# Counting and sorting edges in one pass: batches of eight chunks, one-hots in a ring of sixteen

## The chip, the cores and the metric

The kernel runs on one core of one Trainium2 chip. The metric is the device time of one execution in microseconds (us), the median of several runs. A difference of 0.2% (5.8 us) is about what these measurements can tell.

## What is computed

12500 nodes with 256 features, 200000 edges sorted by destination. A graph layer adds weighted messages along the edges, a feed-forward layer with one of eight experts per node follows.

```python
def _L0_gnn_ref(x, W, edge_row, edge_col, edge_val):
    support = jnp.matmul(x, W)
    msgs = support[edge_col] * edge_val[:, None]
    out = jax.ops.segment_sum(msgs, edge_row, num_segments=N_NODES)
    return out
...
x = x + _L0_gnn_ref(_layernorm(x, axis=-1), L0_gnn_W, src, dst, edge_weight)
x = x + _L0_ffn_ref(_layernorm(x, axis=-1)[None], ...)[0]
```

In the call, src are the rows that messages are summed into, dst the rows that they are read from. The edges lie in the order of dst, so the summing side is out of order: that is what the sort is for.

## The kernel before

The work runs in stages on one core: load the edges; count; sort (with the product of the normalised x and W, called support, beside it); build messages chunk by chunk and write them to buckets in DRAM; read each bucket back and sum it; route; run the experts. The change touches the first three.

**The data.** P = 128. A chunk is CT = 14 tiles of 128 edges; there are CH = 112 chunks. A bucket is the block of 128 nodes that a message is summed into, BLOCKS = 98 of them. `key` holds each edge's bucket. A one-hot of a chunk (`ohb`, 128 x 14 x 98, f16) says for each edge which bucket it has. Messages of one chunk and bucket are packed in rows of four (K4).

**Counting** (`count_buckets`, all 112 chunks): VectorE makes the one-hot of a chunk in a ring of four (L849), TensorE forms its prefix sum over the edges in PSUM bank c mod 2 by 14 matmuls (L1506), ScalarE copies it to `upto`, which holds all chunks (L1303). For every eight chunks TensorE draws the totals (L1514) and ScalarE copies them to `tot`. In the meantime VectorE also makes the value tables `val` (L860 to L873) and `rank`, the place of an edge among those of its bucket in a chunk (L876 to L880). When all is counted, VectorE makes from `tot` the number of rows `n4`, their running sum `cumc`, the offsets `excl`, `gap` and `step_h` for all chunks at once, with two matmuls between (L884 to L898), then the overflow flag and the table `take` (L900 to L904).

**Sorting** (`sort_chunks`; ScalarE's part is `support`), seven turns of 16 chunks, two batches of HALF = 8 in each. For chunk c VectorE makes the one-hot of chunk c+1 a second time (L849), multiplies the one of c by the starts of the buckets (`prod`, L931), makes `ridge` (L936), reduces what TensorE summed for chunk c-1 (`zread`, L911), and after every fourth chunk adds `planeno` (`place_rows`, L916). In chunks 3 to 5 of a batch it takes statistics of the next group of seven x blocks (L951 to L957), and in chunk 7 the scales (`norm_scale`, L806, L808). TensorE, for chunk c: `starts(c+1)` into bank (c+1) mod 2 (L1533, L1535), `x_times_w` (L1551), `x_transpose` (L1543), the four ridge matmuls (L1574), seven sums of the product (L1582). ScalarE: copy the starts to `start_h` (L1341), copy the transposes to `xTs` (L1352), store the support block twice (L1324, L1325), normalise the next rows (L1314). After seven blocks of a batch there is no block left for its eighth chunk.

**What sets the order.** Each engine runs its program as written; semaphores join them. `starts(c+1)` waits until ScalarE has copied the starts of chunk c-1 (`b_start`). The copy of start_h for chunk c waits for the product of chunk c-2. SP issues DMAs in this order: the edges, W, x groups 0 and 1, gate weights, then 13 zero fills of `buf` (L488), 15 of `bounce` (L494, L497), and then for each group g: wait for the transposes of group g, load x group g+2 (L465), wait for its support, store it (L505). The statistics of group 2 wait for the load behind the fills.

Of the kernel before, what the change touches and what calls it, by code (L numbers as in the profile page):

```python
# [5 lines left out]
def bass_gnn_then_top1_ffn(  # L6
# [20 lines left out]
    f16 = mybir.dt.float16  # L27
    bf16 = mybir.dt.bfloat16
    ALU = mybir.AluOpType
# [3 lines left out]
    P = 128  # L33
# [77 lines left out]
    with ctx:  # L111
# [72 lines left out]
        tmp_g = sb_in(front_mid, "tmp_g", [P, TILES])  # L184
# [26 lines left out]
        same = sb_in(front, "same", [P, CH, CT], f16)  # L211
# [16 lines left out]
        planeno = sb_in(front, "planeno", [P, 4, PL])  # L228
# [78 lines left out]
        m_excl = sem("m_excl")  # L307
        m_gap = sem("m_gap")
# [4 lines left out]
        b_oh = sem("b_oh")  # L313
# [293 lines left out]
        def _(pool):  # L607
# [29 lines left out]
            count(planeno[:, :, :], [[0, 4], [1, PL]], by_row=PL)  # L637
# [146 lines left out]
        def _(dve):  # L784
# [67 lines left out]
            def count_buckets(it):  # L852
                for i in range(HALF):
                    c = it * HALF + i
                    since(dve, a_v, c - 3)
                    one_hot(c, i % 4, a_oh)
            turns(dve, 2 * SWEEPS, count_buckets)


# [5 lines left out]
            link(nc.vector.tensor_scalar(tmp_g[:, :], tmp_f[:, :], 0.0, None, ALU.is_lt))  # L865
            link(nc.vector.scalar_tensor_tensor(tmp_g[:, :], tmp_f[:, :], float(P - 1), tmp_g[:, :], ALU.is_gt, ALU.add))
            link(nc.vector.tensor_reduce(late[:, 0:1], tmp_g[:, :], AX.X, ALU.add))
# [7 lines left out]

            link(nc.vector.memset(rank[:, :, :], 1.0))  # L876
# [5 lines left out]

            dve.wait_ge(a_totread, 2 * SWEEPS)
            link(nc.vector.tensor_scalar(n4_i[:, :], tot[:, :], float(K4 - 1), None, ALU.add))  # L884
            link(nc.vector.tensor_scalar(n4_i[:, :], n4_i[:, :], 2, None, ALU.arith_shift_right))
            link(nc.vector.tensor_copy(n4[:, :], n4_i[:, :]))
            nc.vector.tensor_copy(n4_h[:, :], n4_i[:, :]).then_inc(m_n4, 1)
            link(nc.vector.tensor_tensor_scan(cumc[:, :], ones[:, 0:CH], n4[:, :], 0.0, ALU.mult, ALU.add))
            dve.wait_ge(m_excl, 1)
# [904 lines left out]
```

## Time and profile before

| | |
|---|---|
| median of 3 runs | 2924.62 us (2924.55 to 2924.89) |
| the profiled execution | 2929.55 us |
| its span, first to last instruction | 2927.7 us |
| mean granted TensorE clock | 0.939 |
| busy over the span: TensorE, VectorE, ScalarE, GpSimd | 88%, 78%, 37%, 47% |
| counting pass, VectorE | 35.9 to 129.9 us |
| value tables, rank, offsets, flags, take | 129.9 to 171.3 us |
| sort | 171.3 to 516.1 us |
| first matmul of the message stage | 528.8 us |

The profile is of one execution; its durations add up to its own 2929.55 us, and the runs stand 4.9 us lower. Shares of the whole span say little here, since the stages have different limits: the sort is an eighth of the span. The stretches have to be read one by one.

### The profile page before, as it was taken

To read this page: it belongs to the slowest core of one execution; us is meant where nothing else is said; L and a number is where in the kernel's file an instruction comes from. 1 tells how busy PE (TensorE), PEld (TensorE's weight loads), DVE (VectorE), ACT (ScalarE), POOL (GpSimd) and SP (SyncE) were. 2 spreads that over 40 slices of the span, in tenths; PEclk is the share of its full clock that TensorE was granted. 3 is DMA by queue.
4 is the path that set the end of the run, shared out by engine and by line. 5 is a ranking of instruction groups with operands and counts; after the bars stand their busy time and mean duration, and the time that the engine had idled before them with its cause. 6 is when DMAs were issued, how large, how long until landed. Compare 5 with 4: busy or idle time off the path is not lost.

```text
span 2927.7 us, 61999 instructions
## 1 busy us (share of the span) xinstructions
PE 2590.8 (88%) x18931; PEld 2308.4 (79%) x18932; DVE 2284.7 (78%) x6094; ACT 1077.7 (37%) x2261; POOL 1385.3 (47%) x1365
## 2 busy tenths in 40 slices
PE   5747777799999999979999999999997899999996
PEld 5736666688888888878888888888897788888895
DVE  6978998788888888778888888888654576766775
ACT  1224444466666666600000000000164545544552
POOL 1012222466666666655555555555367334332333
PEclk9978999899999999989999999999955999999998
DMA  9993332799999999999888888888662222221221
GB/s 315 404 355 114 113 113 101 263 356 353 363 357 358 356 358 358 348 365 338 267 267 267 266 265 261 269 265 265 223 219 76 90 80 76 74 67 34 79 74 39
DMA packets 277504, 674.18 MB, mean 230 GB/s; under 512 B 44619, under 2 KB 112860, under 8 KB 277327
## 3 DMA queue, kind: packets, MB, share of 16 engines
q0 software_dynamic: 145920, 469.77, 45.3%
q1 hardware_dynamic: 131407, 202.33, 20.0%
q8 instruction: 77, 1.26, 0.2%
q14 instruction: 100, 0.82, 0.1%
HBM read 351.44 MB, written 376.23 MB: 249 GB/s over the span
## 4 chain that ended last, share of the span: by engine, by line
PE 76%; ACT 8%; DVE 7%; issue 4%; DMA 3%; DVEq 2%; POOL 1%; ACTq 0%; SPq 0%; POOLq 0%
PE ps L1651 29%; PE ps L1619 13%; PE ps L1755 8%; PE ps L1742 6%; ACT msg L1374 5%; PE ps L1608 4%; PE ps L1551 3%; PE ps L1704 2%; PE ps L1506 2%; PE ps L1582 2%; PE ps L1597 2%; PE ps L1688 1%; DMA xin<-in_x_dram 1%; ACT h L1456 1%; ACT hT L1462 1%
## 5 line engine op out<-in xcount | busy, mean ns | idle before, releaser
L1651 PE MATMUL ps<-msg 128*128 128x256 f32 x3920 | 847.8, 380 | 15.9 <-DVE msg L1074 15.9
L1651 PEld LDWEIGHTS ps<-msg 128*128 128x128 f32 x3920 | 747.6, 191 | 115.9 <-DVE msg L1074 16.2
L701 POOL DMA_INDIRECT msg<-bounce,take_ring x490 | 489.9, 1000 | 355.9 <-issue 354.8
L683 POOL DMA_INDIRECT bounce<-msg,put x448 | 484.0, 1080 | 242.2 <-issue 134.9
L1619 PE MATMUL ps<-win,oht 128*128 128x256 f32 x3584 | 542.5, 294 | 48.8 <-ACT msg L1374 48.8
L1374 ACT ACTIVATE msg<-ps 128x512 f32<-128x512 f32 x896 | 487.1, 595 | 238.5 <-PE ps L1619 238.5
L1074 DVE TENSOR_SCALAR msg<-iota,codes,msg 128x128 f32<-128x128 f32 x1960 | 552.1, 356 | 18.6 <-DVE codes L1070 0.8
L1619 PEld LDWEIGHTS ps<-win,oht 128*128 128x128 f32 x3584 | 457.7, 190 | 94.2 <-ACT msg L1374 85.6
L1037 DVE TENSOR_SCALAR oht<-ps,iota_p 128x512 fp32r<-128x512 f32 x448 | 305.4, 745 | 117.5 <-PE ps L1608 117.5
L1295 ACT ACTIVATE sd<-ve 128x7 f32<-128x7 f32 x28 | 6.0, 214 | 884.4 <-DVE ve L802 884.4
L1755 PE MATMUL ps<-w2p,hT 128*128 128x256 f32 x2304 | 298.9, 290 | 14.4 <-DVE hT L1248 14.0
L1755 PEld LDWEIGHTS ps<-w2p,hT 128*128 128x128 f32 x2304 | 286.6, 196 | 24.1 <-DVE hT L1248 22.1
L1742 PE MATMUL ps<-fxT,w1p 128*128 128x512 f32 x1152 | 273.2, 397 | 14.7 <-issue 11.6
L775 POOL DMA_INDIRECT out_dram<-res,fidx x128 | 141.1, 1103 | 297.5 <-DVE res L1272 238.1
L664 POOL TENSOR_TENSOR sout<-swhole,sout 128x256 fp32r<-128x256 f32 x98 | 75.6, 771 | 433.3 <-ACT swhole L1325 433.3
L1742 PEld LDWEIGHTS ps<-fxT,w1p 128*128 128x128 f32 x1152 | 219.5, 192 | 61.6 <-issue 12.3
L1456 ACT ACTIVATE h<-ps,b1s 128x512 f32<-128x512 f32 x192 | 133.0, 693 | 266.9 <-PE ps L1742 211.2
L1248 DVE TENSOR_TENSOR hT<-h,hT 128x512 fp32r<-128x512 f32 x192 | 128.0, 691 | 114.0 <-ACT hT L1462 111.2
L849 DVE TENSOR_TENSOR ohb<-iota_bh,key 128x1372 f16<-128x1372 f16 x224 | 193.2, 899 | 7.1 <-PE ps L1506 4.3
L1070 DVE TENSOR_SCALAR codes<-msg,used 128x4 f32<-128x4 f32 x490 | 119.3, 243 | 63.9 <-DMA msg<-bounce,take_ring 41.7
L1462 ACT ACTIVATE hT<-ps,b1s 128x512 fp32r<-128x512 f32 x192 | 132.9, 692 | 0.0
L750 POOL DMA_INDIRECT buf<-xr,slots x98 | 96.0, 980 | 70.5 <-DVE slots L1193 45.6
(224 smaller groups left out, 3158.8 us busy)
## 6 DMA issues: line engine op xcount, KB each, us to landing
bounce<-zero SPq DMA_DIRECT2D x13, 3612.0 KB, 33.7
win<-support_dram SPq DMA_DIRECT2D x112, 256.0 KB, 5.8
support_dram<-sout SPq DMA_DIRECT2D x14, 1792.0 KB, 6.6
buf<-zero SPq DMA_DIRECT2D x13, 1280.0 KB, 14.6
fin_rows<-buf SPq DMA_DIRECT2D x32, 520.0 KB, 3.8
xin<-in_x_dram SPq DMA_DIRECT2D x13, 896.0 KB, 5.1
xr<-in_x_dram SPq DMA_DIRECT2D x13, 896.0 KB, 19.8
out_dram<-xr SPq DMA_DIRECT2D x13, 896.0 KB
```

Source lines behind the costliest of these rows:

```text
L683: pool.indirect_dma_start(out=bounce, out_offset=bass.IndirectOffsetOnAxis(ap=put[:, k, r:r + 1], axis=0), in_=msg[:, k * PL + r, :], in_o ...
L701: pool.indirect_dma_start(out=msg[:, slot, :], out_offset=None, in_=bounce, in_offset=bass.IndirectOffsetOnAxis(ap=take_ring[:, i // GB, i ...
L849: nc.vector.tensor_tensor(halved(ohb[:, r, :, :]), twice(iota_bh[:, :], BLOCKS), along(key2[:, bass.ds(c * CT, CT), :], BLOCKS), ALU.is_eq ...
L1037: nc.vector.tensor_scalar(oht[:, k % 2, q * K4:(q + 1) * K4, :].rearrange("p c m -> p (c m)"), ps[:, 1 + q, :], iota_p[:, 0:1], None, ALU. ...
L1074: done = nc.vector.tensor_scalar(oh2(slot)[:, k, :], iota_1[:, :], codes[:, i % 2, j, k:k + 1], msg[:, slot, K4 * D + K4 + k:K4 * D + K4 + ...
L1374: nc.scalar.activation(msg[:, k * PL + pair // 2, pair % 2 * 2 * D:(pair % 2 + 1) * 2 * D], ps[:, 5 + pair % 2, :], ACT.Copy).then_inc(g_m ...
L1456: nc.scalar.activation(h32[:, f % 4, :], ps[:, HB[f % 4], :], ACT.Relu, bias=b1s[:, bass.ds(e, 1), f])
L1462: nc.scalar.activation(hT[:, 0, f, :], ps[:, HB[f % 4], :], ACT.Relu, bias=b1s[:, bass.ds(e, 1), f]).then_inc(f_hs, 1)
L1619: done = nc.tensor.matmul(ps[:, 5 + pair % 2, i * D:(i + 1) * D], oht[:, k % 2, pair * 2 + i, :], win[:, k, part * D:(part + 1) * D], star ...
L1651: done = nc.tensor.matmul(ps[:, i % 2, 0:D], oh2(slot)[:, k, :], msg[:, slot, k * D:(k + 1) * D], start=j == 0 and k == 0, stop=j == BPL - ...
L1742: last = nc.tensor.matmul(ps[:, HB[f % 4], :], w1p[e][:, a, k, f * P:(f + 1) * P], fxT[:, b, k, :], start=k == 0 and a + b == 0, stop=k == ...
L1755: last = nc.tensor.matmul(ps[:, 5 + i // 2, i % 2 * D:(i % 2 + 1) * D], hT[:, a, f, i * P:(i + 1) * P], w2p[e][:, b, f, :], start=f == 0 a ...
```

## The change

The counting pass over all chunks is gone. Eight chunks are counted ahead of the sort, and each batch of the sort then counts the next batch beside its own work. `ohb` has 16 slots, `prod` is gone: the product is written over the one-hot. `upto` has 16 slots as well. Prefix sums all go to bank 0 and the starts all to bank 1. The offsets of a batch are worked out in three steps of the batch before: `count_rows` in chunk 5, `place_buckets` in chunk 6, `take_step` in chunk 7, with the matmuls `totals`, `offsets` and `steps` in bank 7. `place_rows` runs once for eight chunks. The statistics move from chunks 3 to 5 to chunks 4 and 5. The late tests, the flag and `take` move behind the sort. The value tables and `rank` stay ahead of it. SP's and GpSimd's programs are as before, but for the size of `planeno`.

```diff
-        ohb = sb_in(front, "ohb", [P, 4, CT, BLOCKS], f16)
-        prod = sb_in(front, "prod", [P, 2, CT, BLOCKS], f16)
+        ohb = sb_in(front, "ohb", [P, SWEEP, CT, BLOCKS], f16)
-        upto = sb_in(front, "upto", [P, CH, BLOCKS], f16)
+        upto = sb_in(front, "upto", [P, SWEEP, BLOCKS], f16)
...
-            def count_buckets(it):
...
-            turns(dve, 2 * SWEEPS, count_buckets)
+            def count_rows(at):
+                cut = bass.ds(at * HALF, HALF)
+                dve.wait_ge(a_totread, at + 1)
+                nc.vector.tensor_scalar(n4_i[:, cut], tot[:, cut], float(K4 - 1), None, ALU.add).then_inc(m_up, 1)
...
+                nc.vector.tensor_copy(n4_h[:, cut], n4_i[:, cut]).then_inc(m_n4, 1)
+            def place_buckets(at):
...
+                dve.wait_ge(m_excl, at + 1)
+                nc.vector.tensor_copy(excl[:, cut], ps[:, 7, HALF:2 * HALF]).then_inc(m_off, 1)
...
+                nc.vector.tensor_tensor(gap[:, cut], gap[:, cut], excl[:, cut], ALU.subtract).then_inc(m_gap, 1)
+            def take_step(at):
+                dve.wait_ge(m_step, at + 1)
+                nc.vector.tensor_copy(step_h[:, bass.ds(at * HALF, HALF)], ps[:, 7, 2 * HALF:3 * HALF]).then_inc(m_ready, 1)
+            for k in range(HALF):
+                one_hot(k, k, a_oh)
...
             def sort_chunks(it):
...
-                    if not (last and i == SWEEP - 1):
-                        one_hot(c + 1, (i + 1) % 4, b_oh)
+                    ahead = not (last and h == 1)
+                    if ahead and k < HALF // 2:
+                        for n in range(2 * k, 2 * k + 2):
+                            one_hot(it * SWEEP + (h + 1) * HALF + n, (1 - h) * HALF + n, a_oh)
...
-                    nc.vector.tensor_tensor(prod[:, i % 2, :, :], ohb[:, i % 4, :, :],
+                    nc.vector.tensor_tensor(ohb[:, i, :, :], ohb[:, i, :, :],
...
+                    if k == 5:
+                        count_rows(it * 2 + h + 1)
+                    if k == 6:
+                        place_buckets(it * 2 + h + 1)
-                    if k == 3:
+                    if k == 4:
                         dve.wait_ge(s_xin[o], (it + (h + 1) // 2) * 16 + 16)
...
+            def take_prefix(c, r):
+                act.wait_ge(a_v, c + 1)
+                nc.scalar.activation(upto[:, r, :], ps[:, 0, 0:BLOCKS], ACT.Copy).then_inc(a_upto, 1)
...
-                        nc.scalar.activation(start_h[:, i % 2, :], ps[:, i % 2, 0:BLOCKS], ACT.Copy).then_inc(b_start, 1)
+                        nc.scalar.activation(start_h[:, i % 2, :], ps[:, 1, 0:BLOCKS], ACT.Copy).then_inc(b_start, 1)
+                        if ahead and j < HALF // 2:
+                            take_prefix(it * SWEEP + (h + 1) * HALF + 2 * j, (1 - h) * HALF + 2 * j)
...
+            def prefix(c, r):
+                pe.wait_ge(a_oh, c + 1)
+                since(pe, a_upto, c)
+                for t in range(CT):
+                    done = nc.tensor.matmul(ps[:, 0, 0:BLOCKS], from_h[:, :], ohb[:, r, t, :], start=t == 0, stop=t == CT - 1)
+                done.then_inc(a_v, 1)
...
             def starts(c, r):
-                since(pe, b_start, c - 1)
+                since(pe, b_start, c)
...
                         x_times_w(it * BU + j - 1, (j + 1) % 2)
+                    if ahead and k < HALF // 2:
+                        prefix(it * SWEEP + (h + 1) * HALF + 2 * k, (1 - h) * HALF + 2 * k)
                     if k < GB:
                         x_transpose(it * BU + j, j)
+                    if ahead and k < HALF // 2:
+                        prefix(it * SWEEP + (h + 1) * HALF + 2 * k + 1, (1 - h) * HALF + 2 * k + 1)
+                    if ahead and k == HALF // 2:
+                        totals(it * 2 + h + 1, 1 - h)
+                    if ahead and k == 6:
+                        offsets(it * 2 + h + 1)
+                    if ahead and k == 7:
+                        steps(it * 2 + h + 1)
```

TensorE, chunk 2 of the first batch of the sort, before: starts, x times W, transposes, ridge, sums of the product.

```order
L1533 MATMUL ps<-upto,ident_h 128x98 [waits b_start]
L1535 MATMUL ps<-four_h,n_h 128x98
L1551 MATMUL ps<-Ws,xTs 128x256 [waits s_high,s_xts]
L1551 MATMUL ps<-Ws,xTs 128x256
L1543 MATMUL ps<-ident,xin 128x128 [waits s_xts,s_xn]
L1543 MATMUL ps<-ident,xin 128x128
L1574 MATMUL ps<-step_h,ridge 128x1 [waits b_ridge]
L1574 MATMUL ps<-step_h,ridge 128x1 x3
L1582 MATMUL ps<-prod,ident_h 128x196 [waits b_zread,b_prod]
```

The same chunk now (L1566 is starts, L1583 x times W, L1575 the transposes, L1535 a prefix sum):

```order
L1566 MATMUL ps<-upto,ident_h 128x98 [waits b_start]
L1567 MATMUL ps<-four_h,n_h 128x98
L1583 MATMUL ps<-Ws,xTs 128x256 [waits s_high,s_xts]
L1583 MATMUL ps<-Ws,xTs 128x256
L1535 MATMUL ps<-ohb,from_h 128x98 [waits a_upto,a_oh]
L1535 MATMUL ps<-ohb,from_h 128x98 x13
L1575 MATMUL ps<-ident,xin 128x128 [waits s_xts,s_xn]
L1575 MATMUL ps<-ident,xin 128x128
L1535 MATMUL ps<-ohb,from_h 128x98 [waits a_upto,a_oh]
L1535 MATMUL ps<-ohb,from_h 128x98 x13
L1618 MATMUL ps<-step_h,ridge 128x1 [waits b_ridge]
```

A prefix sum stands on each side of the transposes, and each waits for ScalarE's copy of the one before it.

ScalarE, from one start_h to the next in a chunk of the sort, before:

```order
L1341 ACTIVATE start_h<-ps 128x98 [waits b_z,b_prod]
L1352 ACTIVATE xTs<-ps 128x256 [waits s_xt,s_sp]
L1324 ACTIVATE sout<-ps 128x256 [waits s_sp,s_S]
L1325 ACTIVATE swhole<-ps 128x256
L1314 ACTIVATE xin<-xin,nmr,rs 128x256
L1341 ACTIVATE start_h<-ps 128x98 [waits b_z,b_prod]
```

The same now, in chunks 0 to 3 of a batch:

```order
L1365 ACTIVATE start_h<-ps 128x98 [waits b_z,b_prod]
L1323 ACTIVATE upto<-ps 128x98 [waits a_v]
L1379 ACTIVATE xTs<-ps 128x256 [waits s_xt,s_sp]
L1323 ACTIVATE upto<-ps 128x98 [waits a_v]
L1348 ACTIVATE sout<-ps 128x256 [waits s_sp,s_S]
L1349 ACTIVATE swhole<-ps 128x256
L1338 ACTIVATE xin<-xin,nmr,rs 128x256
L1365 ACTIVATE start_h<-ps 128x98 [waits b_z,b_prod]
```

Two copies of prefix sums have come in between, the second of them ahead of the support block, the normalisation and the next start_h.

## Rows read from the trace of the kernel before

**Rows 1.** Busy time by stretch: us, busy us (x instructions) per engine, clock, DMA share, GB/s.

```profile
59.27:129.89 70.62, 65.50 (x1310) 63.22 (x1308) 69.06 (x89) 24.03 (x99) 0.00 (x0) 1.00 1.03 401
129.89:171.31 41.42, 4.63 (x48) 3.79 (x44) 38.49 (x56) 2.23 (x8) 0.00 (x0) 0.57 1.03 406
228.59:491.38 262.79, 190.45 (x1610) 158.20 (x1610) 236.58 (x562) 124.86 (x407) 58.77 (x77) 0.94 0.32 114
```

**Rows 2.** SP in order of time: start us, us to issue, line, transfer.

```profile
183.25 8.02 SPq L497 DMA_DIRECT2D bounce<-zero  x1
192.53 5.42 SPq L465 DMA_DIRECT2D xin<-in_x_dram  x1
```

**Rows 3.** VectorE in order of time: start us, us, operation [idle before, releaser].

```profile
35.87 11.84 DVE L849 TENSOR_TENSOR ohb<-iota_bh,key 128x1372 f16<-128x1372 f16 x15
...
165.50 0.22 DVE L884 TENSOR_SCALAR n_i<-tot 128x112 int32<-128x112 f32 x1
...
215.86 1.08 DVE L951 BATCH_NORM_STATS2 stats<-xin 128x6 f32<-128x256 f32 x3 [7.69 <-DMA xin<-in_x_dram]
```

**Rows 4.** VectorE in order of time, within one chunk of the sort.

```profile
380.79 0.87 DVE L931 TENSOR_TENSOR prod<-ohb,start_h 128x1372 f16<-128x1372 f16 x1 [0.60 <-DVE ohb L849]
381.58 0.35 DVE L936 TENSOR_SCALAR ridge<-iota_r,excl 128x512 f16<-128x512 f16 x1
381.84 0.35 DVE L911 TENSOR_REDUCE zsel<-ps 128x196 f32 x1
```

**Rows 5.** ScalarE in order of time, in the sort.

```profile
372.72 0.60 ACT L1314 ACTIVATE xin<-xin,nmr,rs 128x256 f32<-128x256 f32 x1 [3.00 <-DVE nmr L808]
...
380.45 0.25 ACT L1341 ACTIVATE start_h<-ps 128x98 f16<-128x98 f32 x1
381.69 0.38 ACT L1352 ACTIVATE xTs<-ps 128x256 f32<-128x256 f32 x1 [0.99 <-PE ps L1543]
381.97 0.38 ACT L1324 ACTIVATE sout<-ps 128x256 fp32r<-128x256 f32 x1
...
382.50 0.61 ACT L1314 ACTIVATE xin<-xin,nmr,rs 128x256 f32<-128x256 f32 x1
382.99 0.26 ACT L1341 ACTIVATE start_h<-ps 128x98 f16<-128x98 f32 x1
384.37 0.39 ACT L1352 ACTIVATE xTs<-ps 128x256 f32<-128x256 f32 x1 [1.12 <-PE ps L1543]
```

**Rows 6.** VectorE in order of time, the scales that end three batches.

```profile
349.28 0.18 DVE L806 RECIPROCAL rs<-sd 128x7 f32<-128x7 f32 x1
...
372.26 0.19 DVE L806 RECIPROCAL rs<-sd 128x7 f32<-128x7 f32 x1
...
397.10 0.19 DVE L806 RECIPROCAL rs<-sd 128x7 f32<-128x7 f32 x1
```

**Rows 7.** TensorE in order of time, in the counting pass.

```profile
124.74 0.88 PE L1514 MATMUL ps<-last_h,upto 128*98 128x1 f16 x8
125.81 5.21 PE L1506 MATMUL ps<-ohb,from_h 128*128 128x98 f16 x112 [0.19 <-issue]
```

**Rows 8.** TensorE in order of time, in the sort.

```profile
373.60 2.04 PE L1551 MATMUL ps<-Ws,xTs 128*128 128x256 f32 x4
...
382.81 0.21 PE L1533 MATMUL ps<-upto,ident_h 128*128 x1
...
383.83 0.38 PE L1543 MATMUL ps<-ident,xin 128*128 128x128 f32 x2
```

**Rows 9.** VectorE in order of time, the aggregates of a batch.

```profile
366.87 0.58 DVE L955 BATCH_NORM_AGGREGATE mv<-stats 128x2 f32<-128x6 f32 x7
```

**Rows 10.** Busy time by stretch, five microseconds with a clock drop.

```profile
325.00:330.00 5.00, 5.00 (x27) 4.23 (x26) 2.97 (x5) 2.27 (x7) 0.58 (x1) 0.50 0.00 0
```

**Rows 11.** VectorE in order of time, at the end of the sort.

```profile
515.93 0.16 DVE L916 TENSOR_TENSOR place<-ps,planeno 128x16 uint32<-128x16 f32 x1
...
526.41 0.36 DVE L994 COPY pairs<-val 128x196 bf16<-128x196 bf16 x1 [4.24 <-DMA support_dram<-sout]
```

More of the change, by code:

```diff
@@ L938, in sort_chunks @@
                         zread(c - 1, (i + 1) % 2)
[L939 to L942 removed]
+                    if not ahead:
                         continue
                     g, o = it * 2 + h + 1, 1 - h
[L945 removed]
+                    if k == 5:
[3 more added lines that the diff above has]
+                    if k == 4:
                         dve.wait_ge(s_xin[o], (it + (h + 1) // 2) * 16 + 16)
@@ L1340, in support @@
                         act.sem_inc(a_taken, 1)
-                        nc.scalar.activation(start_h[:, i % 2, :], ps[:, i % 2, 0:BLOCKS], ACT.Copy).then_inc(b_start, 1)
+                        nc.scalar.activation(start_h[:, i % 2, :], ps[:, 1, 0:BLOCKS], ACT.Copy).then_inc(b_start, 1)
+                        ahead = not (last and h == 1)
+                        if ahead and j < HALF // 2:
+                            take_prefix(it * SWEEP + (h + 1) * HALF + 2 * j, (1 - h) * HALF + 2 * j)
                         if j == GB:
@@ L1517, in _ @@
-            turns(pe, 2 * SWEEPS, count_buckets)
-            pe.wait_ge(m_n4, 1)
-            nc.tensor.matmul(ps[:, 4, 0:CH], before[:, :], n4[:, :], start=True, stop=True).then_inc(m_excl, 1)
-            pe.wait_ge(m_gap, 1)
-            nc.tensor.matmul(ps[:, 5, 0:CH], diff[:, :], gap[:, :], start=True, stop=True).then_inc(m_step, 1)
-            nc.tensor.matmul(ps[:, 6, 0:BLOCKS], cumc[:, CH - 1:CH].to_broadcast([P, P]), ident[:, 0:BLOCKS], start=True, stop=True)
-            pe.wait_ge(m_late, 1)
@@ L1526, in _, with totals @@
-            nc.tensor.matmul(ps[:, 7, 0:1], ones[:, :], late[:, 3:4], start=True, stop=True).then_inc(m_sum, 1)
-            pe.wait_ge(m_ready, 1)
+            def prefix(c, r):
[4 more added lines that the diff above has]
+                done.then_inc(a_v, 1)
+            def totals(at, h):
+                pe.wait_ge(a_upto, at * HALF + HALF)
+                since(pe, m_ready, at)
+                for k in range(HALF):
+                    done = nc.tensor.matmul(ps[0:BLOCKS, 7, k:k + 1], upto[:, h * HALF + k, :], last_h[:, :], start=True, stop=True)
+                done.then_inc(a_tot, 1)
@@ new lines, in offsets, with steps @@
+            def offsets(at):
+                pe.wait_ge(m_n4, at + 1)
+                nc.tensor.matmul(ps[:, 7, HALF:2 * HALF], before[:, :], n4[:, bass.ds(at * HALF, HALF)], start=True, stop=True)\
+                    .then_inc(m_excl, 1)
+            def steps(at):
+                pe.wait_ge(m_gap, at + 1)
+                nc.tensor.matmul(ps[:, 7, 2 * HALF:3 * HALF], diff[:, :], gap[:, bass.ds(at * HALF, HALF)], start=True, stop=True)\
+                    .then_inc(m_step, 1)
+            for k in range(HALF):
+                prefix(k, k)
@@ L1562, in sort_chunks @@
                     if not (last and i == SWEEP - 1):
-                        starts(c + 1, (i + 1) % 2)
+                        starts(c + 1, (i + 1) % SWEEP)
+                    ahead = not (last and h == 1)
                     j = h * GB + k
@@ L1586, in _ @@
             x_times_w(BLOCKS - 1, (BLOCKS - 1) % 2)
+            pe.wait_ge(b_zread, CH)
+            nc.tensor.matmul(ps[:, 3, 0:BLOCKS], cumc[:, CH - 1:CH].to_broadcast([P, P]), ident[:, 0:BLOCKS], start=True, stop=True)
+            pe.wait_ge(m_late, 1)
+            nc.tensor.matmul(ps[:, 7, 0:1], ones[:, :], late[:, 3:4], start=True, stop=True).then_inc(m_sum, 1)
             pe.wait_ge(s_tables, 1)
```

145 lines of the change are left out of this document (68 added, 77 removed).

## The prediction

> **What bounds the kernel now.** I read the stages first, by busy time in stretches of the span [rows 1]. Up to 171 us the DMA engines are full (share 1.03), VectorE is 98% busy in the counting pass, and at 228 to 491 us, in the sort, VectorE is 90% busy while DMA has fallen to 0.32. VectorE thus looks like the bound of both passes, and the counting pass looks like 90 us to be had. Two things that busy shares don't show speak against it.
>
> The first is a wall. SP issues its last zero fill at 183.25, then the load of x group 2 at 192.53, and that issue itself takes 5.42 us because the queue is full [rows 2]. VectorE has stood idle for 7.69 us when it gets these rows at 215.86, in chunk 11, ahead of its normalisation statistics [rows 3]. The diff doesn't touch SP's program: 13 fills of buf and 15 of bounce stay ahead of that load, all in one queue that moves at its full rate from 59 us on at the latest [rows 1]. However early the sort starts, it stands at this load until about 215.9 (at best 1.2 us sooner, since SP now doesn't wait from 191.3 to 192.5 for group 0's transposes). **So what the counting pass costs before 171 us is hidden behind the fills, and taking it out frees nothing by itself.**
>
> The second is a loop through ScalarE. In the chunk at 380.8 VectorE's product starts 0.09 us after the end of the start_h copy that was running then, although its one-hot had been ready for 0.6 us [rows 4, 5]. The chain: TensorE's transposes of x end, ScalarE wakes 0.16 later, copies xTs, copies the support block twice, normalises the next rows, and only then copies start_h. VectorE multiplies, TensorE sums, and the next transposes follow. This chain spans two chunks, because starts(c+1) only waits for the copy of chunk c-1, and so costs 2.6 to 2.7 us a chunk, no more than VectorE's own work. The measured pace is 22.98 us for a batch of eight chunks (349.28 to 372.26) and 24.84 for the next, in which the clock of TensorE drops [rows 6]; the 11 batches between the same instruction at 228.59 and at 491.38, the bounds of the last stretch of [rows 1], took 23.89 on average, so about half of them hold such a drop.
>
> **What the change removes.** 112 one-hots from the front (112 x 0.80 = 90 us, with the waits 94 us), and the 112 second ones from the sort: each is now made once. What is left ahead of the sort: keys are ready at 35.9, value tables and rank take 35.6 us (129.89 to 165.50), eight one-hots 6.4, the small steps about 3: the sort starts near 81 instead of 171.3 [rows 1, 3]. It then does batch 0 and half of batch 1, some 55 us, and stands from about 135 to 215.9. Nothing late remains to be saved but the work done ahead.
>
> **What it adds to the sort.** The number of one-hots within the sort is what it was, 8 a batch, but bunched two to a chunk in chunks k = 0 to 3. New on TensorE in these chunks: two prefix sums of 14 matmuls each. In the counting pass 112 matmuls, eight prefix sums, last 5.21 us, with the tail of the last; so one is 0.63 and two are 1.26; the eight totals are 0.88 [rows 7]. New on ScalarE: two copies of 0.25 in each of these chunks. New on VectorE: ten steps over 8 columns a batch, 0.25 each from start to start (the first of the chain of before, over 112 columns, is 0.22 long) [rows 3]. The product is now written over its input; no row shows such a form, and by the nearest row (0.78 from start to start, same shape, separate output) I take no change, between -0.1 and +0.1 us a chunk, or 10 us either way in all.
>
> **The step that decides: bank 1.** starts(c+1) used to wait for start_h of chunk c-1, two banks in turn. Now all starts use one bank, and it waits for start_h of chunk c. The two-chunk chain becomes a one-chunk chain, and the prefix sums are put into it. At full clock, for k = 0 to 3, counted from the moment at which start_h(c) is copied: starts and x times W, 1.02 (382.81 to 383.83 [rows 8]); prefix sum, 0.63; then the second prefix sum must wait until ScalarE has copied the first out of the one bank 0: end 0.16 after the last issue, wake 0.16, copy 0.25, wake back 0.10, together 0.67, and the transposes (0.38) lie beneath it; second prefix sum 0.63, its end and the wake 0.30; ScalarE copies it, 0.2, stores the block, 0.53 (381.97 to 382.50), normalises, 0.49 (382.50 to 382.99), copies start_h(c+1), 0.26 [rows 6]; wake 0.10. **Sum 4.85; since such wakes overlap in part, I take 4.75.** TensorE's ridge and product sums (0.75) and VectorE's work (two one-hots 1.57, product 0.79, ridge 0.26, reduction 0.27: 2.9) [rows 4] both lie beneath the ScalarE part.
> Chunk 4: 1.02 + 0.30 + totals 0.88 + wake 0.16 + copies 0.1 + 0.53 + 0.49 + 0.26 + 0.10 = 3.85.
> From the product of chunk 5 VectorE is last: chunk 5, 1.3 of its own, four count steps 0.9, three statistics 1.0, aggregates and variance 0.8 [rows 3, 9]: 4.0 in all. Chunk 6: 1.3 + 1.1 for place_buckets: 2.4. Chunk 7: 1.3 + take_step 0.2 + scale 0.5: 2.0. Then ScalarE's wake, its normalisation of 0.60 and start_h: 0.95 [rows 5].
> Batch: 4 x 4.75 + 3.85 + 8.4 + 0.95 = **32.2 us at full clock**, against 22.98.
> Clock drops: with one, x times W alone lasted 2.04 us [rows 8], twice what it and starts took together above; the granted clock of such a stretch read 0.50, the lower level of 1.2 GHz [rows 10]. The loop holds 2.9 us of TensorE's issue; at half the clock each passage costs 2.9 more. A drop lasts 1 or 2 passages; I take 3.5 us and, as before, every second batch: 1.75. **33.95 us a batch.**
>
> **Sum.** Batch 2 starts 3.3 us earlier (215.9 + 4 statistics 1.4 + 8.4 = 225.7, against 229.0). Eleven batches: 11 x (33.95 - 23.89) = +110.7. The last batch has no work ahead: a passage is then 1.56 from starts to ScalarE's wake (382.81 to 384.37 [rows 5, 8]), xTs 0.28, and 0.53 + 0.49 + 0.26 + 0.10 as above, 3.22; six of them, one of 2.7 without a normalisation, the turn and the tail are 25.3, against 24.2 before: +1.1. The late tests, the flags and take (about 3 of the 5.8 us between 165.50 and 171.31) move behind the sort; there VectorE idles 4.24 us for the support store [rows 11], so they are hidden, and cost up to 3 if that cover goes. Total +108.5: the profiled execution would take 2929.55 + 108.5 = 3038.1, and the median 2924.62 + 108.5 = **3033.1 us**. The stages behind the sort have unchanged work.
>
> **Rivals.** (B) The single banks cost nothing and TensorE's own work sets the pace: 190.45 us busy over 88 chunks is 2.16 a chunk [rows 1]; 4 x (2.16 + 1.26) + 3.0 + 9.35 = 26.1 a batch, 11 x 2.2 - 2.2 = +22, **2947 us**. For it: copies of 0.25 are short beside the matmuls. Against: the order of the program, in which start_h is ScalarE's last step of a chunk.
> The Trainium skill (TensorE: Matmul & The Clock Gate, section HAM oscillation) reports of one kernel that "Adding PSUM double-buffering gave no further gain"; by that, taking it away would cost little here, and B would be the time.
> (C) VectorE goes on setting the pace: 236.58 / 88 = 2.69 a chunk, 21.5 a batch and 2.5 for the new steps: 24.0 a batch, about as before, and **2924 us**. Against: the same as against B, and TensorE alone would need more.
> (D) Faster: the wall gives way. If group 2 did not queue behind the fills, the sort would run through from 81. It decides below 31.5 us a batch (81 + 13 x 31.5 + 25.3 = 516); at the 26.1 of B it ends at 446, **2855 us**; at my own 33.95 even this gives 548, 32 us slower. With the wall standing, faster needs a batch under 24.1 us. Against: SP's issues are in one order and unchanged.
> (E) The clock falls in every batch for two passages: 32.2 + 5.8 = 38.0, 11 x 14.1 - 2.2 = +153, **3078 us**. For it: TensorE now stops about 1 us in each of the chunks 0 to 3, and longer around chunks 5 to 7; against it, it is busy for about 70% of a batch, as before.
> The same page of the Trainium skill (section A second HAM failure mode: psum-queue depth-cycling) has a kernel whose frequent micro-idles between matmul groups made the clock oscillate; by that rule E would be the likelier.
>
> **How the numbers follow.** Forecast 0.66, E 0.14, B 0.10, C 0.05, D 0.05. Forecast's own range: 0.2 us either way in each passage is 9 us, drops between none and one a batch are 19 either way, the product 10: 3000 to 3065. To hold 8 in 10 it reaches up to E and a little below: 2985 to 3080. Between 0.2% faster and slower (5.8 us, about what a measurement of this kernel can tell) lies C, 0.04 of it; faster 0.05; slower 0.91.
>
> **What would show it.** In the profile after: VectorE idle for some 80 us until x group 2 lands near 215; after it batches of 32 to 36 us, with starts released by start_h copies and passages of 4.7 to 4.9 us in k = 0 to 3; the end of the sort near 625. A batch near 26 would mean B; group 2 well before 215 would mean D; clocks under 0.85 over the sort would mean E. The sum is wrong if ScalarE's copy of start_h is not what TensorE waits for, or if the stages behind the sort change at all.

## The result, and the profile after

| | before | after |
|---|---|---|
| median | 2924.59 us (4 runs) | 3017.21 us (4 runs, 3015.67 to 3017.98) |
| ratio, 95% interval | | 1.0314 [1.0301, 1.0327] |
| the profiled execution | 2929.55 us | 3017.98 us |
| its span | 2927.7 us | 3015.8 us |
| mean granted TensorE clock | 0.939 | 0.930 |
| first select of the message stage | 526.41 us | 615.99 us |
| from there to the end of the span | 2401.3 us | 2399.8 us |

The change costs 92.6 us between the medians and 88.4 between the profiled executions; the two differ because the profiled execution of before stood 4.9 us above its median and that of after 0.8. All of it lies ahead of the first select; the stages behind differ by 1.5 us.

VectorE of the changed kernel in order of time (start us, us, operation [idle before, releaser]): the end of the work ahead, the wall, the scales of batches 1, 2 and 12, the end of the sort and the first select, which answer to [rows 3, 6, 11].

```profile
129.85 0.36 DVE L912 TENSOR_REDUCE zsel<-ps 128x14 f32<-128x196 f32 x1
...
208.87 1.41 DVE L960 BATCH_NORM_STATS2 stats<-xin 128x6 f32<-128x256 f32 x4 [78.67 <-DMA xin<-in_x_dram]
...
218.40 0.18 DVE L808 RECIPROCAL rs<-sd 128x7 f32<-128x7 f32 x1
...
252.15 0.18 DVE L808 RECIPROCAL rs<-sd 128x7 f32<-128x7 f32 x1
...
579.01 0.18 DVE L808 RECIPROCAL rs<-sd 128x7 f32<-128x7 f32 x1
...
606.18 0.18 DVE L917 TENSOR_TENSOR place<-ps,planeno 128x32 uint32<-128x32 f32 x1
606.27 0.21 DVE L975 TENSOR_SCALAR tot<-excl 128x112 f32<-128x112 f32 x1
...
615.99 0.36 DVE L1016 COPY pairs<-val 128x196 bf16<-128x196 bf16 x1 [1.23 <-DMA support_dram<-sout]
```

The sort starts at 79.35 us, 92 us earlier than before, and VectorE then waits 78.67 us for x group 2, where it waited 7.69 before. Most of what the counting pass gave is spent in this one wait. The fills stand in front of the load, as in [rows 2]; SP of the changed kernel:

```profile
58.25 118.91 SPq L496 DMA_DIRECT2D bounce<-zero  x14
177.19 7.61 SPq L499 DMA_DIRECT2D bounce<-zero  x1
184.84 6.31 SPq L467 DMA_DIRECT2D xin<-in_x_dram  x1
```

Busy time by stretch (us; busy us and instructions per engine; clock; DMA share; GB/s): ahead of x group 2, and a stretch of the sort that answers to the third of [rows 1].

```profile
81.00:216.00 135.00, 45.92 (x510) 37.87 (x508) 40.46 (x108) 24.88 (x86) 8.72 (x12) 0.69 0.98 385
228.00:491.00 263.00, 203.43 (x2156) 165.99 (x2153) 179.49 (x472) 108.77 (x368) 40.68 (x56) 0.95 0.24 83
```

In the first stretch VectorE works for 40 of 135 us. In the second it is busy for 68%, where it was busy for 90% before, and TensorE for 77% (72% before). 263 us now hold eight batches instead of eleven.

One passage of a chunk with k below 4, TensorE in order of time, beside [rows 8]:

```profile
297.65 0.22 PE L1566 MATMUL ps<-upto,ident_h 128*128 128x98 f16 x1 [0.79 <-ACT start_h L1365]
297.73 0.21 PE L1567 MATMUL ps<-four_h,n_h 128*128 128x98 f16 x1
297.86 1.10 PE L1583 MATMUL ps<-Ws,xTs 128*128 128x256 f32 x4
298.80 0.79 PE L1535 MATMUL ps<-ohb,from_h 128*128 128x98 f16 x14
299.43 0.40 PE L1575 MATMUL ps<-ident,xin 128*128 128x128 f32 x2
300.03 0.79 PE L1535 MATMUL ps<-ohb,from_h 128*128 128x98 f16 x14 [0.20 <-ACT upto L1323]
300.66 0.27 PE L1618 MATMUL ps<-step_h,ridge 128*128 x4
300.79 0.80 PE L1626 MATMUL ps<-ohb,ident_h 128*128 128x196 f16 x7
302.34 0.22 PE L1566 MATMUL ps<-upto,ident_h 128*128 128x98 f16 x1 [0.76 <-ACT start_h L1365]
```

and ScalarE in the same passage, beside [rows 5]:

```profile
297.34 0.25 ACT L1365 ACTIVATE start_h<-ps 128x98 f16<-128x98 f32 x1
299.63 0.25 ACT L1323 ACTIVATE upto<-ps 128x98 f16<-128x98 f32 x1 [2.03 <-PE ps L1535]
299.97 0.38 ACT L1379 ACTIVATE xTs<-ps 128x256 f32<-128x256 f32 x1
300.86 0.25 ACT L1323 ACTIVATE upto<-ps 128x98 f16<-128x98 f32 x1 [0.50 <-PE ps L1535]
301.00 0.38 ACT L1348 ACTIVATE sout<-ps 128x256 fp32r<-128x256 f32 x1
301.27 0.39 ACT L1349 ACTIVATE swhole<-ps 128x256 f32<-128x256 f32 x1
301.53 0.61 ACT L1338 ACTIVATE xin<-xin,nmr,rs 128x256 f32<-128x256 f32 x1
302.02 0.26 ACT L1365 ACTIVATE start_h<-ps 128x98 f16<-128x98 f32 x1
```

Both rows of the starts (L1566) are released by the copy of start_h, and both stand idle for 0.8 us first. The second prefix sum waits 0.20 for the copy of the first. ScalarE's last prefix copy begins at 300.86, and behind it in its program stand the two stores and the normalisation, 1.16 us, before start_h. Passage: 302.34 - 297.65 = 4.69 us. The turn of a batch, on TensorE:

```profile
319.84 0.22 PE L1566 MATMUL ps<-upto,ident_h 128*128 128x98 f16 x1 [0.47 <-ACT start_h L1365]
...
320.05 2.05 PE L1583 MATMUL ps<-Ws,xTs 128*128 128x256 f32 x4
321.89 1.35 PE L1535 MATMUL ps<-ohb,from_h 128*128 128x98 f16 x14
```

Here x times W takes 2.05 us instead of 1.10 and the next prefix sum 1.35 instead of 0.79: the granted clock of 318 to 323 us reads 0.69, against 1.00 in the 21 us ahead of it.

### The profile page after: what moved, and what is told of

The parts are those of the page before. It is cut to its first block, busy times and chain, and to the rows that moved or that the text cites. A ratio compares the mean times of both kernels' runs of the same rounds, so it can differ in the third digit from the quotient of the medians.

```text
span 3015.8 us, 61680 instructions
## 1 busy us (share of the span) xinstructions
PE 2611.9 (87%) x18983; PEld 2307.4 (77%) x18984; DVE 2209.2 (73%) x6085; ACT 1077.9 (36%) x2261; POOL 1383.6 (46%) x1365
## 4 chain that ended last, share of the span: by engine, by line
PE 65%; ACT 7%; DVE 4%; issue 3%; DMA 1%; DVEq 1%; POOL 1%; ACTq 0%; POOLq 0%; SPq 0%
PE ps L1699 28%; PE ps L1667 13%; PE ps L1803 8%; PE ps L1790 6%; ACT msg L1405 5%; PE ps L1656 3%; PE ps L1752 2%; PE ps L1645 2%; PE ps L1736 1%; ACT h L1487 1%; ACT hT L1493 1%; DMA fin_rows<-buf 1%; PE ps L1769 0%; DVE guard L1292 0%; DVE guard L1283 0%
## 5 line engine op out<-in xcount | busy, mean ns | idle before, releaser
L1790 PE MATMUL ps<-fxT,w1p 128*128 128x512 f32 x1152 | 273.2, 397 | 15.1 <-issue 11.5
L1790 PEld LDWEIGHTS ps<-fxT,w1p 128*128 128x128 f32 x1152 | 219.4, 192 | 62.1 <-issue 12.2
L938 DVE TENSOR_TENSOR ohb<-ohb,start_h 128x1372 f16<-128x1372 f16 x112 | 100.9, 901 | 134.1 <-issue 85.8
L1535 PEld LDWEIGHTS ps<-ohb,from_h 128*128 128x128 f16 x1568 | 88.1, 105 | 54.8 <-DVE ohb L851 34.8
## 6 DMA issues: line engine op xcount, KB each, us to landing
bounce<-zero SPq DMA_DIRECT2D x13, 3612.0 KB, 32.2
```

The lines of the kernel that those rows point to most:

```text
L1790: last = nc.tensor.matmul(ps[:, HB[f % 4], :], w1p[e][:, a, k, f * P:(f + 1) * P], fxT[:, b, k, :], start=k == 0 and a + b == 0, stop=k == ...
```

## The experiments

Each ran beside the kernel before on the same chip; the medians of before were 2924.1 to 2924.9 us, and 2926.8 beside e11 to e13. **Theory A** is the forecast: a wall at x group 2, then a loop through ScalarE's program order, paid for with single banks. **Theory B** is its rival: the single banks cost nothing and TensorE's own work is the pace. The experiments ask in turn for the bank, the order, the wall, the clock, and in the end for a null result that neither explains.

**e1: the starts in two banks again** (changed kernel; the totals, offsets and steps move to bank 0, and TensorE waits until the steps are read before the first prefix sum of a batch overwrites them).

```diff
-                since(pe, b_start, c)
-                nc.tensor.matmul(ps[:, 1, 0:BLOCKS], ident_h[:, :], upto[:, r, :], start=True, stop=False)
...
+                since(pe, b_start, c - 1)
+                nc.tensor.matmul(ps[:, 1 + 6 * (r % 2), 0:BLOCKS], ident_h[:, :], upto[:, r, :], start=True, stop=False)
...
```

> The changed kernel with the starts in two banks again (1 and 7), starts(c+1) waiting for start_h of chunk c-1 as in the kernel before; totals, offsets and steps go to bank 0 instead. Loop theory (the single bank of the starts makes ScalarE's chain last in every chunk, 4.69 us in chunks 1 to 3): these passages fall to TensorE's own work with the copy it waits for between two prefix sums, 2.16 + 1.26 + 0.2 = 3.6 us, chunk 4 by some 0.7, a batch from 32.8 to about 28, the whole from 3017 to about 2957 (2945 to 2975). Rival (the added work itself, prefix sums on TensorE and small steps on VectorE, makes the batch long): batch stays at 31 to 33, the whole at 3000 or more.

Measured: 2988.82 us, ratio 1.0219 [1.0202, 1.0236]; mean batch 30.44 us, passages of 3.94. The bank holds part of the loss, 28 us, but 60 were expected. TensorE shows what is last now, in two passages in a row:

```profile
315.22 1.10 PE L1583 MATMUL ps<-Ws,xTs 128*128 128x256 f32 x4 [0.16 <-ACT swhole L1349]
...
319.19 1.10 PE L1583 MATMUL ps<-Ws,xTs 128*128 128x256 f32 x4 [0.17 <-ACT swhole L1349]
```

x times W waits for the copy swhole (L1349), since its own result has one bank, 6, in both kernels. ScalarE's order is still the loop; only its exit has moved from start_h to swhole.

**e2: start_h copied early** (changed kernel; ScalarE copies start_h of chunk c+1 right behind the last prefix copy of chunk c, ahead of stores and normalisation; one bank stays).

```diff
...
+                        copy_starts(c + 1, i + 1)
                         if not (head and h == 0 and j == 0):
                             if j:
                                 store_block(n - 1, it, h, j - 1)
```

> The changed kernel, bank 1 still single, but ScalarE copies start_h of chunk c+1 right after the second prefix copy of chunk c, ahead of the support block and the normalisation. Loop theory: the 1.3 us of store and normalisation leave the chain from prefix sum to start_h; passages of chunks 0 to 3 about 3.7 instead of 4.69, a batch about 28.5, the whole about 2965 (2950 to 2985). Rival (added work): 3000 or more. If only the bank as such mattered (a conflict of reads and writes in it), no change: 3017.

Measured: 2973.01 us, ratio [1.0146, 1.0180]; passage 4.10, mean batch 29.80. Four instructions in another order give more than the second bank does. B falls with e1 and e2: with TensorE's work unchanged, both moved the time.

**e3: one bank for the starts, in the kernel of before.** Nothing else of the change is in it.

```diff
-                since(pe, b_start, c - 1)
+                since(pe, b_start, c)
```

(and ps bank 1 in place of bank c mod 2.)

> The kernel before with this one part of the change: all starts in one bank, starts(c+1) waiting for start_h of chunk c. Loop theory: a passage without prefix sums is 3.2 us where the batch gave 2.9 a chunk, a batch 26 instead of 23.9, the whole about 2953 (2940 to 2965). Rival (the single bank is harmless without prefix sums): within 5 us of 2925.

Measured: 2979.4 us, ratio [1.0168, 1.0202]: +55 us, twice what I expected. TensorE:

```profile
298.42 0.21 PE L1533 MATMUL ps<-upto,ident_h 128*128 x1 [1.09 <-ACT start_h L1341]
...
301.84 0.21 PE L1533 MATMUL ps<-upto,ident_h 128*128 x1 [1.10 <-ACT start_h L1341]
```

A passage is 3.42 us, against 2.6 to 2.7 before, and TensorE stands idle for 1.1 us in each; the mean batch is 28.51 against 23.89. Not all of this is the wait itself. The clock falls more often here: over 228 to 491 us it reads 0.87, against 0.94 before. Of the eleven batches three have it low for three passages in a row and take 30.3 us, and one has it low for two and takes 29.2, where most others, with one such passage, take 27.7 to 27.8:

```profile
342.91 2.07 PE L1551 MATMUL ps<-Ws,xTs 128*128 128x256 f32 x4
347.55 2.05 PE L1551 MATMUL ps<-Ws,xTs 128*128 128x256 f32 x4
352.14 2.05 PE L1551 MATMUL ps<-Ws,xTs 128*128 128x256 f32 x4
```

A passage then takes 4.6 to 4.7 us, and the four longer batches together cost some 9 us more than four with one such passage. Taking a bank away costs 55 us here, with these drops in it, and giving it back in e1 brings 28. In e1 other waits of the same loop stand just behind it; how the 27 us between the two divide into such waits and the clock was not measured.

**e4: the bounce fills between the groups** (changed kernel; of the 15 fills 14 move, one to each group g, behind its load of x group g+2).

```diff
...
                     load_x(g + 2)
+                fill_bounce(g * GB)
```

> The changed kernel with the 14 zero fills of bounce that lie group by group moved from ahead of the load of x group 2 to behind each load of a group, one a group. Wall theory (before this load the sort stood 78.7 us): no stand at group 2, the sort runs through from 79 at 32.8 us a batch and ends near 532 instead of 606; the whole about 2944 (2935 to 2960). Rival (something else than the fills holds the load, or they are paid for later): 3000 to 3017.

Measured: 2938.99 us, ratio [1.0032, 1.0066], 78 us less than the changed kernel. VectorE no longer stands at group 2. The scale that starts batch 2 comes at 141.48 us instead of 218.40:

```profile
141.48 0.18 DVE L810 RECIPROCAL rs<-sd 128x7 f32<-128x7 f32 x1
```

The wall is real and hid what the counting pass gave.

**e5: rank built three times** (changed kernel; 41 us more of VectorE ahead of the sort).

```diff
-            link(nc.vector.memset(rank[:, :, :], 1.0))
...
+            for _ in range(3):
+                link(nc.vector.memset(rank[:, :, :], 1.0))
```

(with the 13 steps of the loop under it.)

> The changed kernel in which VectorE builds rank three times instead of once ahead of the sort, 41 us of extra work with the same result. Wall theory: the sort stood 78.7 us at the load of x group 2, so 41 us more ahead of it are hidden, and the time stays at 3017 (3010 to 3024); the stand shrinks to some 38 us. Rival (work ahead of the sort is on the path): 3058.

Measured: 3017.03 us, ratio [1.0301, 1.0333]; 41 us of work cost nothing. VectorE's wait for x group 2 shrinks from 78.67 to 37.15 us, by just this work:

```profile
210.12 1.41 DVE L961 BATCH_NORM_STATS2 stats<-xin 128x6 f32<-128x256 f32 x4 [37.15 <-DMA xin<-in_x_dram]
```

**e10: support store and start_h first** (changed kernel; as e2, and the last prefix copy of a chunk, and the copy of the totals, go behind the stores).

```diff
...
-                        if ahead and j < HALF // 2:
-                            take_prefix(it * SWEEP + (h + 1) * HALF + 2 * j + 1, (1 - h) * HALF + 2 * j + 1)
...
+                        copy_starts(c + 1, i + 1)
                         if not (head and h == 0 and j == 0):
...
+                        if ahead and j < HALF // 2:
+                            take_prefix(it * SWEEP + (h + 1) * HALF + 2 * j + 1, (1 - h) * HALF + 2 * j + 1)
...
```

> The changed kernel, same banks; ScalarE copies start_h of the next chunk and stores the support block before the second prefix copy of a chunk, which now waits alone. Theory after the first four runs (behind the bank of the starts stood the bank of x times W, which held the two-bank kernel at 3.94 and the early copy at 4.10 us a passage): with both copies out of the chain a passage falls to TensorE's own 3.6 to 3.7 us, 0.3 to 0.5 below those; a batch 27.5 to 29, since the clock may still fall at each turn; the whole 2945 to 2965. Rival (TensorE or VectorE was already the bound in those two kernels): passages stay at 3.9 and the time at 2973 or more.

Measured: 2952.05 us, ratio [1.0078, 1.0109]; passage 3.63, mean batch 27.24. TensorE at and behind a turn:

```profile
300.85 2.04 PE L1589 MATMUL ps<-Ws,xTs 128*128 128x256 f32 x4
...
304.13 0.79 PE L1541 MATMUL ps<-ohb,from_h 128*128 128x98 f16 x14 [0.20 <-ACT upto L1323]
...
305.61 1.09 PE L1589 MATMUL ps<-Ws,xTs 128*128 128x256 f32 x4
```

In chunks 0 to 3 only 0.20 us a passage is left as a stall. One bank for the starts, with a good order on ScalarE, costs little there; the order of four copies was worth 65 us.

**e9: e10 and e4 together.**

> Both cures in the changed kernel: the order of ScalarE of e10_store_and_start_first and the bounce fills between the groups. If the two causes are separate and add, the whole lies below the kernel before: no stand at group 2, 13 batches of 27.5 to 29 from 79 us on, end of the sort near 470 to 480, the whole 2875 to 2895. If the fills between the groups are paid back once the batches are short (a load of x behind a fill arrives too late), 2900 to 2930.

Measured: 2867.70 us, ratio [0.9794, 0.9821], **1.9% faster than the kernel before**. The two edits gave 65 and 78 us apart, 143 in sum, and 149.5 together; the time lies 7 us below the range that I expected.

**e12: the bounce fills between the groups, in the kernel of before.**

> The kernel of before with the one edit of e4: each bounce fill issued one per group, behind the load of group g+2. Theory (the wall costs the kernel of before only the idle time that stands in front of it, 7.69 us): 2916 to 2919, ratio 0.997. So only the single pass, which brings the sort ahead of the wall, can gain more by moving the fills (e4: -78 us). Rival 1: the fills themselves compete with the loads of the sort and nothing is gained: 2924. Rival 2: other waits behind the wall are due to it as well, and 15 us or more are gained.

Measured: 2916.56 us, ratio 0.9968 [0.9955, 0.9980], 9 to 10 us less. The same edit is worth 78 us behind a short front and 10 behind a long one: before, the wall was nearly as late as VectorE itself.

**e11: work for TensorE's idle time at the turn** (e9 with 30 small multiplications a batch).

```diff
+                    if ahead and k in (6, 7):
+                        idle_work(18 if k == 6 else 12)
                     pe.wait_ge(b_ridge, c + 1)
```

> The kernel of e9 with work for TensorE alone in its idle time at the turn of a batch: 18 multiplications of a 128x128 identity in chunk 6 and 12 in chunk 7, into a part of bank 0 that nobody reads, placed before the wait for VectorE's ridge (they last some 0.05 us each, 0.95 and 0.65 us, against 1.17 and 0.75 us of idle time found there in e9). Nothing that the output needs is changed. In e9 x times W after the turn lasts 2.04 us instead of 1.09 in each of 12 batches, and the one batch without such a drop took 25.60 us, against 27.2 to 27.6 for the others. Theory (the clock falls because TensorE stands still at the turn, and the drop is paid in full): the drops go, 12 x 1.7 = 20 us less, some 2847 (2843 to 2855). Rival 1 (the drop is hidden beside VectorE, which is 89% busy): x times W at 1.09, and the time stays at 2867. Rival 2 (the idle time is not what lowers the clock): x times W stays at 2.04, the time at 2867 or a few us above.

Measured: 2855.72 us, ratio 0.9754 [0.9741, 0.9768]; against e9 it is 12 us less by the medians and 15 by the ratios, where 20 were expected. TensorE around the turn:

```profile
311.32 1.17 PE L1598 MATMUL ps<-ident_h 128*128 128x128 f16 x18
...
314.37 0.83 PE L1598 MATMUL ps<-ident_h 128*128 128x128 f16 x12
...
316.11 1.09 PE L1591 MATMUL ps<-Ws,xTs 128*128 128x256 f32 x4
```

x times W no longer takes 1.5 us or more in any batch, and the batches take 25.6 to 26.5 us where all but the first took 27.1 to 27.6; the mean over 12 is 25.97. The granted clock over 109 to 455 us reads 0.98, against 0.94 in e9. The same turn in e9, with its two gaps:

```profile
293.08 0.27 PE L1626 MATMUL ps<-step_h,ridge 128*128 x4 [1.05 <-DVE ridge L945]
...
295.48 0.27 PE L1626 MATMUL ps<-step_h,ridge 128*128 x4 [0.75 <-DVE ridge L945]
...
296.88 2.04 PE L1591 MATMUL ps<-Ws,xTs 128*128 128x256 f32 x4
```

Useless work shortened the kernel by filling two gaps of about a microsecond. A drop does not follow every such pair of gaps: the first two turns of e9 both have gaps of 0.84 or 0.85 and 0.72 us (at 102.88 and 105.40, and at 128.48 and 131.01), and only the second has a drop behind it. The sort gains 14.9 us (first select 465.29 to 450.38), and 3.7 of them are lost again behind it.

**e13: the same in the changed kernel** (with 10 more at the end of chunks 4, 5 and 7).

> The changed kernel with the same multiplications of an identity in TensorE's idle time: 18 in chunk 6 and 12 in chunk 7 before the wait for the ridge, and 10 at the end of chunks 4, 5 and 7, before the starts that wait 0.5 to 1.0 us for the copy by ScalarE. In the profile after, x times W lasts 1.8 to 2.1 us in ten places, nine of them at a turn, and batches take 31.6 us without such a drop and up to 33.8 with one; the mean is 32.78. Theory: the drops at the turns go, (32.78 - 31.6) x 11 = 13 us less: 3004 (3000 to 3010). Rival (the clock falls for another reason, or the loop through ScalarE hides the drop): 3015 to 3018.

Measured: 3012.46 us, ratio 1.0294 [1.0280, 1.0308], 5 to 6 us less where 13 were expected. The sort did what the theory says: batches of 31.6 and 31.9 us, mean 31.66, one drop left at 214.17, and the first select 12.2 us earlier (603.80). But from there to the end the span is 2406.4 us, 6.6 more than in the changed kernel. In eleven other profiles this stretch is 2399.6 to 2401.3 us long, and in that of e11 2403.5. So the kernels with the added multiplications lose 4 to 7 us in stages whose work they don't change. The traces show where: among the experts. From the first to the last multiplication of the experts' first layer it is 617.5 us in e13 and 615.7 in e11, against 611.9 in the changed kernel and 612.1 in e9. TensorE's idle time ahead of these multiplications for which the profile shows no releaser is 17.3 and 14.7 us, against 11.5 and 11.1. The kernel before has 614.9 us with 11.6 of such idle time, so this stretch differs between kernels without them too. Why was not tried, and stays open.

**e6: start_h copied early, in the kernel of before.**

> The kernel before with one edit: ScalarE copies start_h of chunk c+1 right after xTs of chunk c, ahead of the support block and the normalisation. Loop theory (VectorE idles 26 us between 228 and 491 mostly for start_h): a batch falls from 23.9 to between 22.3 and 23, the whole by 10 to 20 us, to about 2910. Rival (these idle times are the clock and the turn of a batch, not the copy's place): within 5 us of 2924.

Measured: 2923.64 us, ratio 0.9999 [0.9989, 1.0008]: nothing gained. Yet VectorE's idle time ahead of its product had fallen, over 228 to 441 us, from 17.2 to 2.8 us. GpSimd and VectorE in one chunk of e6, and VectorE two chunks earlier:

```profile
305.80 0.92 POOL L664 TENSOR_TENSOR sout<-swhole,sout 128x256 fp32r<-128x256 f32 x1 [2.03 <-ACT swhole L1325]
```

```profile
299.69 0.35 DVE L936 TENSOR_SCALAR ridge<-iota_r,excl 128x512 f16<-128x512 f16 x1
...
306.05 0.82 DVE L936 TENSOR_SCALAR ridge<-iota_r,excl 128x512 f16<-128x512 f16 x1
```

The ridge beside GpSimd's difference lasts 0.82 us, alone 0.35. It ends at 306.87, which is 0.35 after 306.52, and 306.52 is where a difference begun at 305.80 and undisturbed (0.72 us) would end. The ridge thus seems to wait until GpSimd is done. Over 228 to 441 us all 26 ridges that run beside a difference take 0.81 or 0.82 us, and the 46 others 0.34 or 0.35. GpSimd's own 0.92 is not explained by this. The theory for the last run follows from that.

**e14: GpSimd's difference cut to 32 columns** (the kernel of e6). The kernel leaves out the low part of support in the other 224 columns, which hold zeros.

```diff
-                        pool.tensor_tensor(out=sout[:, at, D:2 * D], in0=swhole[:, at % 2, :], in1=sout[:, at, 0:D].bitcast(f32),
+                        pool.tensor_tensor(out=sout[:, at, D:D + 32], in0=swhole[:, at % 2, 0:32], in1=sout[:, at, 0:32].bitcast(f32),
```

> The kernel of e6 (before, start_h copied early) with POOL's difference sout = swhole - sout cut from 256 columns to 32; the other 224 columns of the low part of the support rows are left out and hold zeros from one memset on POOL ahead of the sort. All semaphores and waits stay. In e6 the wait for start_h went away, yet nothing was gained: VectorE's ridge lasts 0.82 us wherever it runs beside POOL's difference (302.86 to 303.78, 305.80 to 306.72), 0.35 otherwise (mean 0.514 instead of 0.344 over 228 to 441 us), POOL's difference 0.93 instead of 0.76. Theory (the two engines hold each other up when they run at once, and this ate the gain of e6): ridge back at 0.35, VectorE's round of a chunk 2.69 -> 2.2 us, then TensorE with 2.2 to 2.3 sets the pace; 0.3 us in some 75 chunks: -20 us, 2904 (2895 to 2912). Rival 1 (the ridge is long for another reason, such as the clock or its input): ridge stays at 0.5 in the mean and the time at 2920 to 2926. Rival 2 (the ridge was long, but something else bounds e6: x times W, which waits 11.1 us for swhole): ridge at 0.35, VectorE idle instead, time within 5 us of 2923.6.

Measured: 2901.92 us, ratio 0.9921 [0.9907, 0.9935], 23 us less than before and 22 less than e6. The ridge, and for the first two the product, in the groups of VectorE's instructions (xcount | busy us, mean ns | idle before), over 228 to 441 us, in the kernel before, in e6 and in e14:

```profile
L931 DVE TENSOR_TENSOR prod<-ohb,start_h 128x1372 f16<-128x1372 f16 x72 | 64.1, 890 | 17.2 <-DVE ohb L849 9.9 <-issue 7.3
...
L936 DVE TENSOR_SCALAR ridge<-iota_r,excl 128x512 f16<-128x512 f16 x72 | 24.8, 344 | 0.0
```

```profile
L931 DVE TENSOR_TENSOR prod<-ohb,start_h 128x1372 f16<-128x1372 f16 x72 | 68.1, 946 | 2.8 <-DVE ohb L849 1.4 <-issue 1.2
...
L936 DVE TENSOR_SCALAR ridge<-iota_r,excl 128x512 f16<-128x512 f16 x72 | 37.0, 514 | 0.0
```

```profile
L938 DVE TENSOR_SCALAR ridge<-iota_r,excl 128x512 f16<-128x512 f16 x78 | 27.0, 346 | 0.0
```

The ridge takes 344, 514 and 346 ns. In e6 it took 12.2 us more over this stretch than before and the product 4.0, together 16.2, where 14.4 us of waiting had gone. The early copy brought VectorE's ridge beside GpSimd's difference, which before had ended at least 0.65 us ahead of it. e14 does not say how much of its gain the kernel of before would have from the smaller difference alone; that was not tried.

The Trainium skill (SBUF — State Buffer, section SBUF: two separate sides) says that VectorE and GpSimd share a pair of ports, that the one which starts first has it for its whole instruction, and that the other waits; for VectorE this holds where its operation uses both ports for speed, or reads two inputs from SBUF while GpSimd reads SBUF too. The 0.82 us of the ridge agree with that, though no run here shows which way the ridge reads. In e14 the last 0.2 us of the small difference, as the profile has them, lie beside the start of 40 ridges and lengthen none.

## Why the prediction was right, and where its terms were off

The forecast was 3033.1 us (2985 to 3080), the measured time 3017.2. Its two mechanisms are both confirmed by runs of their own: the wall by e4 and e5, the loop through start_h by e1, e2 and e10. Its terms, set against the profile after:

| stretch | before | after | moved | forecast |
|---|---|---|---|---|
| scale that starts batch 2 | at 228.59 | at 218.40 | -10.2 | -3.3 |
| the next eleven batches | 262.79 | 360.61 | +97.8 | +110.7 |
| from there to the last place row | 24.55 | 27.17 | +2.6 | +1.1 |
| to the first select | 10.48 | 9.81 | -0.7 | 0 |
| behind it | 2401.3 | 2399.8 | -1.5 | 0 |
| sum | | | +88.1 | +108.5 |

The sum moved 20 us less than forecast, 13 of them in the batches and 7 at the wall.

**The wall** was put 7 us too late, a step that failed in its size: "at best 1.2 us sooner". SP began the bounce fills 2.1 us earlier (58.25 against 60.32) and was through with them in 126.6 us instead of 131.0; the wait of 1.2 ahead of the load is gone as forecast, and the load took 0.7 longer to arrive. The DMA engines were no faster: 403 GB/s while the fills were issued, in both kernels. But by these rates 51.0 MB moved in the stretch in which SP issued the bounce fills, against 52.8 MB before. So SP was further ahead of the transfers when it came to the load; why, is open. How long VectorE stands still does not change it: in e5, with 41 us more work there, the same took 126.7.

**The passage** of chunks 0 to 3 was 4.69 us against 4.75 (the members in the working add up to 4.83, not 4.85, which changes nothing here), and its members came as listed: the second prefix sum behind the copy out of the one bank 0, then store, normalisation, start_h.

**The clock surcharge** of 1.75 us a batch was the larger part of what made the batches too long (33.95 forecast, 32.78 measured), and the clean batch of 32.2 the smaller. The two batches without a drop took 31.84 and 31.59 us, the nine with one 32.0 to 33.8. A drop thus came more often than the "every second batch" of the working, and cost 0.2 to 2.2 us, not 3.5: the working charged it with the full slowing of one or two passages, but the rows of the turn show it over one x times W and one prefix sum. Mean 32.78; e13 prices all drops together at 1.12 us a batch.

**The tail** held: the late tests, flag and take run from 606.27 to 609.05, and VectorE still waits 1.23 us for the support store behind them (4.24 before), so they cost nothing.

**Product in place:** 0.79 us from start to start, as assumed.

**The rivals.** B and C fell with the batches. D fell because the wall stood, but e4, e10 and e9 show what D needed: with the fills moved and the loop shortened, as in e9, the change does end on the other side of before. D named 31.5 us a batch as the point from which it decides; e4, at 32.7 us a batch, came out 15 us slower than before, and e9, at 27.2, 57 us faster; a straight line between the two crosses zero at about 31.5. E, a drop in each batch for two passages, came nearest in how often, and was wrong in what one costs.

The rule that the forecast quoted from the Trainium skill (TensorE: Matmul & The Clock Gate, section HAM oscillation), of a kernel which gained nothing from a second PSUM bank, does not carry over: by e3 the bank is worth 55 us here, the longer clock drops included.

## What to carry to other kernels

Ask of each saving which wait will be last once it is made: a phase hidden behind a queue of fills gives nothing until the load behind them is moved (10 us before the change, 78 after it). When work is merged into a loop, write down one engine's program order from the instruction that a wait is released by to the one that releases the next, since a copy that others wait for, put last in the slot of an engine that is 41% busy, can set the pace; moving it first is cheaper than a second buffer. And after a wait is gone, look at the durations as well as the idle times: e6 turned 14 us of idle time into 16 us of longer instructions.

## What I had not expected of the hardware

- Short idle times of TensorE at a turn (1.05 to 1.17 and 0.75 us in most batches of e9) precede a stretch at a lower granted clock, in which x times W takes 2.04 us instead of 1.09; with them filled, the clock stays up (0.98 against 0.94) and a batch is 1.2 us shorter. In e3, where TensorE stands idle in every passage, the clock stays low for two or three passages in four of eleven batches (it reads 0.87 over 228 to 491 us, 0.94 before).
- VectorE's ridge takes 0.82 us instead of 0.35 beside GpSimd's difference, and GpSimd's difference 0.92 instead of 0.72: the busy share of VectorE rose from 90% to 97% in e6 with no work added.
- SP got through the same fills in 4.4 us less at the same 403 GB/s, in six kernels with the single pass (126.2 to 126.8 us) against four without it (130.9 to 131.1).
